# Selective-scan and mixture-of-experts kernel: silu of the conv channels moved ahead of the square of y and the copy of its transpose on ACT

### What does this kernel compute?

```python
zxbcdt = u @ in_proj_w                       # z | xBC | dt
dt = softplus(zxbcdt[..., -NHEADS:] + dt_bias)
conv = sum(xp[:, i:i+L, :] * cw[i] for i in range(4)) + conv_bias   # causal, 4 taps
xBC = conv * sigmoid(conv)                   # silu of the 768 conv channels
x, Bm, Cm = split(xBC)
y = ssd(x * dt, A * dt, Bm, Cm) + D * x      # chunked scan
y = y * (z * sigmoid(z))
y = y * rsqrt(mean(square(y)) + EPS) * norm_weight
attn = y @ out_proj_w
x = layernorm(u + attn);  x = layernorm(x + moe(x))
```

### What was edited?

In a step of ACT the silu of the conv channels of chunk `t` moves from the end of the step to just behind the silu of z, so that the square of y and the copy of the transposed y of chunk `t-3` come after it. Its waits go with it: all 18 tap instructions of DVE for chunk `t`, and the y products of chunk `t-2` on PE, which read the same buffer. No instruction, buffer or semaphore is added or taken away.

```diff
@@ -821,6 +821,12 @@
                     wait(act, q_inz, c + 1)
                     wait(act, q_yv, 4 * (c - 1))
                     act.activation(zs[p], bank[2][:, :], ACT.Silu).then_inc(q_silz, 1)
+                c, p = t, par
+                if on(c):
+
+                    wait(act, q_conv, CONV * c + CONV)
+                    wait(act, q_y, c - 1)
+                    act.activation(xs[p], cv[p], ACT.Silu).then_inc(q_silx, 1)
                 c, p = t - 3, 1 - par
                 if on(c):
 
@@ -833,12 +839,6 @@
                     wait(act, q_yt, c + 1)
                     wait(act, q_op, c)
                     act.copy(yT.rearrange("p k t -> p (k t)"), bank[2][:, :]).then_inc(q_yte, 1)
-                c, p = t, par
-                if on(c):
-
-                    wait(act, q_conv, CONV * c + CONV)
-                    wait(act, q_y, c - 1)
-                    act.activation(xs[p], cv[p], ACT.Silu).then_inc(q_silx, 1)
 
             mamba_steps(step)
```

### Where does the old version spend its time?

How to read it: one execution, slowest core, us unless ns; L and a number is a source line. 1 busy time by engine, 2 the same in 40 slices (tenths; PEclk the granted TensorE clock), 3 DMA queues, 4 the chain that set the end, 5 groups by cost and what they waited for, 6 DMA issues and landing times. The chain is left out here.

```text
span 790.2 us, 15102 instructions
## 1 busy us (share of the span) xinstructions
PE 710.9 (90%) x5124; PEld 585.3 (74%) x5124; DVE 531.4 (67%) x1428; ACT 416.9 (53%) x957; POOL 429.3 (54%) x471
## 2 busy tenths in 40 slices
PE   5977999999999999999999414999999999999993
PEld 4865677777777776776775313999999999999992
DVE  1276999999999999999998487244444444434441
ACT  1238777777877887877875100333334333333330
POOL 0014687787787787787676217254444445444422
PEclk9989999999999999999999855999999999999997
DMA  8209300001000400020000810111110111011100
GB/s 274 67 1 319 108 15 28 21 21 29 25 17 28 129 21 28 27 68 29 28 17 25 292 68 22 33 35 33 38 41 28 38 41 40 29 41 36 30 6 0
DMA packets 30668, 42.97 MB, mean 54 GB/s; under 512 B 4637, under 2 KB 25761, under 8 KB 30466
## 3 DMA queue, kind: packets, MB, share of 16 engines
q1 hardware_dynamic: 16354, 15.92, 6.3%
q10 hardware_dynamic: 10496, 16.78, 6.2%
q0 software_dynamic: 3744, 9.31, 3.9%
HBM read 33.61 MB, written 9.31 MB: 54 GB/s over the span
## 5 line engine op out<-in xcount | busy, mean ns | idle before, releaser
L939 DVE SCALAR_TENSOR_TENSOR arena<-bank,arena 128x128 f32<-128x128 f32 x576 | 154.2, 341 | 7.5 <-ACT arena L749 7.3
L419 POOL TENSOR_TENSOR one_pass<-arena 128x1024 fp32r<-128x1024 f32 x64 | 120.1, 1898 | 53.6 <-ACT arena L763 53.6
L700 PE MATMUL bank<-arena 128*128 128x128 f32 x1248 | 146.9, 276 | 0.3 <-issue 0.3
L700 PEld LDWEIGHTS bank<-arena 128*128 128x128 f32 x1248 | 143.6, 193 | 0.7 <-issue 0.6
L712 PE MATMUL bank<-arena 128*128 x624 | 141.0, 379 | 0.0
L865 ACT ACTIVATE arena<-bank,arena 128x128 f32<-128x128 f32 x312 | 89.2, 369 | 83.8 <-PE bank L700 83.8
L712 PEld LDWEIGHTS bank<-arena 128*128 128x128 f32 x624 | 115.6, 190 | 14.1
L525 PEld LDWEIGHTS bank<-arena 128*128 128x128 f32 x768 | 94.5, 196 | 17.9 <-issue 14.5
L525 PE MATMUL bank<-arena 128*128 128x131 f32 x768 | 95.4, 281 | 2.9 <-DVE arena L939 2.8
L1141 DVE TENSOR_TENSOR arena<-bank,arena 128x256 f32<-128x256 f32 x39 | 16.6, 425 | 117.2 <-PE bank L712 117.2
L480 POOL TENSOR_SCALAR arena<-arena 128x1 f32<-128x1 f32 x39 | 8.9, 229 | 137.2 <-DVE arena L1150 137.2
(11 more groups left out here) (170 smaller groups left out, 1202.8 us busy)
## 6 DMA issues: line engine op xcount, KB each, us to landing
arena<-in_L_ffn_W ACTq DMA_DIRECT2D x16, 1024.0 KB, 7.6
arena<-in_L_attn_u SPq DMA_DIRECT2D x16, 256.0 KB, 6.0
arena<-in_L_attn_u SPq DMA_DIRECT2D x32, 128.0 KB, 2.1
x_rows<-arena SPq DMA_DIRECT2D x32, 128.0 KB, 1.7
arena<-in_L_attn_in_proj_w SPq DMA_DIRECT2D x1, 1280.0 KB, 9.7
arena<-in_L_ffn_b SPq DMA_DIRECT2D x1, 1024.0 KB, 4.8
arena<-x_rows,arena POOLq DMA_INDIRECT x39, 3.4
out<-arena POOLq DMA_INDIRECT x39, 2.5
```

The lines of the kernel that those rows point to most:

```text
L419: pool.tensor_tensor(ub[part], heads(values_, c, P), masks[:, M_LE, :].unsqueeze(1) .broadcast_to([P, NH, P]), ALU.mult).then_inc(q_ub, 1)
L700: mm = pe.matmul(bank[(1, 6)[p] + m // 4][:, (m % 4) * P:(m % 4 + 1) * P], w1_cur[p][:, k, m * P:(m + 1) * P], xgT[p][:, k, :], start=(k = ...
L939: dve.scalar_tensor_tensor(out=cv[p][:, m, :], in0=conv_in(m, k, P), scalar=cw_sb[:, m, k:k + 1], in1=cv[p][:, m, :], op0=ALU.mult, op1=AL ...
```

### How long did it take before?

| | |
|---|---|
| time, median of 3 (lowest to highest) | 793.25 us (791.91 to 795.39) |
| profiled execution: its own time, its span | 791.95 us, 790.2 us |
| granted TensorE clock, mean | 0.956 |
| busy share PE / DVE / ACT / POOL | 90% / 67% / 53% / 54% |
| steps of the scan | about 100 to 445 us of the span |
| silu of the conv channels (L841), first to last of 28 starts in 100 to 440 us | 104.6 to 421.5 us: 11.74 us a step |

### Faster or slower?

The edit hardly moved the run time (+0.33%).

| | before | after |
|---|---|---|
| time, median of 22 runs (lowest to highest) | 792.79 us (789.87 to 795.39) | 795.14 us (792.82 to 798.33) |
| ratio after / before, 95% interval | | 1.0033 [1.0021, 1.0046] |
| profiled execution: its own time, its span | 791.95 us, 790.2 us | 797.8 us, 796.0 us |

What follows compares the result with a forecast made beforehand. A two-step loop through DVE's taps, ACT's tail, L812, POOL's list and L1011 was taken to set the scan's pace; 0.5 us more a turn, 0.25 us a step over some 29 steps, 7.3 us, gave 800.5 us, range 795 to 806.

Steps and rivals of the forecast that it cites:

- the term of 0.5 us: Tail of ACT's step: ends at about 328.75 us instead of 328.25, 0.5 us more in a turn of the loop.
- the loop: DVE taps, ACT tail and next table load, L812, POOL list, L1011, taps; one turn spans two steps and sets the pace.
- the prediction's rule: In the scan, ACT's added time per two-step turn costs half in each step: 0.25 us over some 29 steps, 7.3 us.
- The rival that was named: Slack hidden by L1011's wait takes up ACT's delay as POOL's list shortens: 793 us; chance of within 0.5% 0.14.

Runs made afterwards that it cites:

- the shorter square: The kernel after, with ACT's square of y over 384 of its 512 columns: 792.73 us against 792.44 of before, ratio 1.0007.
- the small delay: The kernel before, with one more copy of a 128x1 tile on ACT behind the silu of the conv channels: 792.58 us against 792.44, ratio 1.0006.

### Why was the prediction right in the direction and wrong in the size?

**The main cause.** In each step of the scan ACT's list ends 0.2 us later with the new order. POOL starts its own list only when ACT's copy L812 of the next step releases it, so in some steps it starts that much later. Its small instruction L431 (the mean of the squares, 128x1) then comes too late to run ahead of DVE's L994 (y + D x, both inputs in SBUF) in one step of three, where before it had just come in time. POOL then waits for DVE; its layernorm scale (L441) comes 0.64 us later, and DVE, which takes it at L1011, waits for POOL. Such a step is called late here. Of 27 steps 18 instead of 13 follow a late one and take 12.01 us instead of 11.47, 0.54 us longer: 2.7 of the 2.9 us by which the scan grew (316.95 to 319.81 us). With 0.1 us taken from ACT's list again, by squaring 384 of the 512 columns, the scan was back at 316.92 us and the kernel at 792.7 us. With L431 and two more POOL instructions moved out of reach of L994, no step was late: the old and the new order took 308.65 and 309.13 us in the scan, both about 8 us less than before.

**Right: the direction and the path.** The prediction had the cost go from the tail of ACT's step (the last instructions of its list) by L812, POOL's list and the layernorm scale L441 to DVE's wait at L1011. That is the way it goes: that wait grew from 13.6 to 16.0 us in 340 us of the scan, and with POOL's list rearranged ACT's delay showed as a longer wait of POOL for L812, 0.21 us a step. It also had the idle time of ACT change from a wait for PE into one for DVE's conv taps; it did so in 18 steps, and in 10 the silu waits for the y products of PE. The earlier silu itself gained nothing, as said: from 100 to 440 us neither trace has an engine that waits for it. The time of 795.14 us lies at the very lower end of the range of 795 to 806.

**Wrong: the term of 0.5 us.** The prediction summed four durations on ACT (0.85 + 0.62 + 0.19 + 0.59 = 2.25 us) behind the last tap and found the tail 0.5 us longer. In the trace of after the table load that opens ACT's next step starts 1.94 us behind the start of the silu, since each instruction begins about 0.1 us before the last one ends; the tail is 0.2 us longer. The Trainium skill, page "ScalarE: Activation LUTs", section "What ACT_TABLE_LOAD costs", says that back-to-back activations overlap by about 93 ns; the trace agrees (the silu started at 316.87 us and lasted 0.84, and the square started at 317.62, 0.09 us before the silu ended). The starts of neighbouring rows would have shown it before the change too: there the copy lasts from 326.92 to 327.51 us and the silu starts at 327.40.

**Wrong: that the loop passes on every delay.** The prediction took POOL's list for work that runs without a pause until L441, and DVE's wait at L1011 in every step for proof that the loop is tight. As the loop spans two steps, half of ACT's delay should come out in each step. But POOL's small instructions wait for DVE's L994 and L1001: in a late step L434, behind L431, ends 0.40 us after L1001, and in an early one L439 ends 0.08 us after it. So L441 ends either 0.12 or 0.76 us behind L1006, DVE's last instruction ahead of L1011, and a small delay of ACT moves it not at all or by 0.64 us. A copy that delayed ACT's tail by 0.07 us in the old order left the scan as it was (316.91 us against 316.95), the change's 0.2 us cost 2.9 us, and copies that delayed it by 0.74 us cost 4.8 us, where half of the delay in each of 27 steps would be 10. The wait at L1011 was there in every step, yet two thirds of its average (0.48 us, the mean of 0.80 and 0.16) came from whether POOL and DVE met.

Of the two, the term of 0.5 us made most of the miss in size: with 0.2 us in its place the prediction's rule gives 0.1 us in each of 29 steps, 2.9 us, about what was measured. That this fits is luck, since the same rule is wrong at 0.07 us (0.9 us, none measured in the scan) and at 0.74 us (10 against 4.8).

**Why 0.2 us was enough to matter.** In before, late and early steps take turns. Behind a late step, L431 had started 0.30 us ahead of L994; with ACT 0.22 us later it starts 0.07 us ahead, and lasts 0.80 us instead of 0.19. A third step then catches up, since ACT's silu ahead of it is released by the taps (at 316.87 us) and not by the y products of PE (as the one at 305.39 us): ACT's table load starts 2.60 us ahead of the end of L1006 there instead of 2.07, and L431 is again 0.40 us ahead (331.01 against 331.41 us). A delay of half the size costs nothing: the new order with 0.1 us taken off the square ran the scan as fast as before.

**The rival that was named.** The prediction's other side was that the loop has slack and ACT's delay is taken up, at 793 us. There is such slack behind each late step, but the change is just larger than it: it lies between 0.12 us (the change less the 0.1 us off the square, no cost) and 0.22 us.

### What carries over to other kernels?

Where the same instruction has several durations in the trace (0.19, 0.57 and 0.80 us for one 128x1 operation), it may be waiting inside the instruction, as L431 was here. Put the starts of the other engine's instructions beside it before calling a chain of such instructions a fixed length. A loop with such a meeting in it can answer to a delay in steps, as this one did: nothing up to the margin, then a whole step of cost. So read the margin (how far ahead of the other engine does it start?) and not just the wait. And sum a chain on ACT by the distances between starts, not by durations.

### What did the runs show of the hardware?

POOL and DVE shut each other out, and either can be the one that waits. L431 of POOL (128x1) took 0.19 us alone and 0.51 to 0.80 us when it met DVE's L994, and ended about 0.05 us behind it; with ACT delayed by 0.74 us it was the other way round, and L994 took 0.93 us instead of 0.68 behind POOL's 128x512 multiplication. The Trainium skill, page "SBUF — State Buffer", section "Who interferes with whom", says that a DVE instruction with two SBUF inputs contends with a GpSimd (POOL) instruction that reads SBUF, that the port pair which the two share is an exclusive lock, and that issue order decides who blocks. Both cases agree with that, but the order of the recorded starts does not tell who blocks when they are close: an L431 that started 0.07 us ahead of L994 was still blocked (0.80 us), and of those 0.08 us ahead some were and some were not. L994 and L1001 are the DVE instructions of the scan with both inputs in SBUF, and beside those that read one input from PSUM (L985, L1006) POOL showed no such lengthening.

Not expected was how even the scan is: DVE's wait at L1011 had two values only, 0.15 to 0.16 and 0.79 to 0.81 us, and the 27 steps of before and of two variants with other delays on ACT agree to 0.04 us (316.91 to 316.95), while the time of whole runs scatters by 5 us. The scatter lies outside the scan and goes with TensorE's granted clock there: what is left of the span without the 27 steps was 470.9 us in the trace with a clock of 0.97 in the first 100 us (the shorter square), 473.3 at 0.95 (before), and 474.8 and 476.2 at 0.91 (the small delay, and after).
